# An experts' network with its first and third products in two float32r parts, and a shortened start

## The diff under test

In the experts' stage each float32 product by W1 and W3 becomes three float32r products: high part of x times high part of w, low times high, high times low. The parts are made anew for each tile: ScalarE copies W1, x and W3 into float32r tiles, VectorE subtracts for the low parts of W1 and x, and GpSimd for the low part of W3. The high part of W1 has two buffers; its low part and both parts of W3 have one. 71 tiles are run in place of 72. The addition of the last bias to the residual moves from between the experts' tiles into the routing stage, on GpSimd, and the last weights are loaded at the start of the last stage. In the first stage the angles and sines are made in four quarters, the last three inside the first groups; the loads have several semaphores in place of one; the loop over pairs of groups is unrolled; and SyncE loads the first four heads (48 DMAs) before it stores the last pair of groups.

```diff
 
 
+RING = 4
+Q_PARTS, K_PARTS = (0, 0, 1), (0, 1, 0)
+
+
+def load_head(sp, io, mem, s):
+    q_rows = io.q_parts.rearrange("s b f t -> s (b f) t")
+    k_rows = io.k_parts.rearrange("s b f t -> s (b f) t")
+    j = s % RING
+    for g in range(2):
+        for i, part in enumerate(Q_PARTS):
+            sp.dma_start(mem.qst[HALF * g + DK * i:HALF * g + DK * i + DK, j, :].bitcast(F32),
+                         q_rows[part, DK * s:DK * s + DK,
+                                SEQ // 2 * g:SEQ // 2 * g + SEQ // 2]).then_inc(mem.loaded[j], 16)
+        for i, part in enumerate(K_PARTS):
+            sp.dma_start(mem.kst[HALF * g + DK * i:HALF * g + DK * i + DK, j, :].bitcast(F32),
+                         k_rows[part, DK * s:DK * s + DK, :]).then_inc(mem.loaded[j], 16)
+
+
 def embed_and_project(nc, io, mem, sem):
 
...
+        angle_in, w_in, c_in = sem("a_angle_in"), sem("a_w_in"), sem("a_c_in")
+        x_in = [sem(f"a_x_in{i}") for i in range(3)]
+        X_LOADS = (0, GT), (GT, TPB), (TPB, TILES)
...
+            for pair in range(GROUPS // 2):
+                pair_of_groups(pair)
...
+            for dst, src in ((pos, io.pos), (denom, io.powers), (mem.rby, io.rby)):
+                sp.dma_start(dst[:], src).then_inc(angle_in, 16)
+            sp.dma_start(mem.ident[:], io.ident).then_inc(w_in, 16)
+            first, last = X_LOADS[0]
+            sp.dma_start(mem.xs[:, first:last, :], part_views(io.x)[:, first:last, :]).then_inc(x_in[0], 16)
+            for dst, src in ((wq, io.wq), (wk, io.wk), (wv, io.wv)):
+                sp.dma_start(dst[:], src).then_inc(w_in, 16)
+            for dst, src in ((bv, io.bv), (bq, io.bq), (bk, io.bk)):
                 sp.dma_start(dst[:], src).then_inc(c_in, 16)
-            sp.dma_start(mem.xs[:, 0:TPB, :], part_views(io.x)[:, 0:TPB, :]).then_inc(x_in, 16)
-            sp.dma_start(mem.xs[:, TPB:, :], part_views(io.x)[:, TPB:, :]).then_inc(x_in, 16)
+            for (first, last), there in zip(X_LOADS[1:], x_in[1:]):
+                sp.dma_start(mem.xs[:, first:last, :], part_views(io.x)[:, first:last, :]).then_inc(there, 16)
...
                                          parts[:, g, w, s, :, :].bitcast(F32)).then_inc(stored[g], 16)
 
-            run_rounds(sp, store, GROUPS // 2)
+            for pair in range(GROUPS // 2 - 1):
+                store(pair)
+
+
+            for j in range(2):
+                sp.wait_ge(stored[j], 2 * 64)
+            sp.wait_ge(ready0, 4)
+            for head in range(RING):
+                load_head(sp, io, mem, head)
+            store(GROUPS // 2 - 1)
             for j in range(2):
                 sp.wait_ge(stored[j], 4 * 64)
 
@@ -164,10 +197,15 @@
 
         @block.scalar
...
+            def sines(quarter):
+                tiles = slice(GT * quarter, GT * quarter + GT)
+                act.wait_ge(angles_ready, 2 * quarter + 1)
+                nc.scalar.activation(enc_v[:, tiles, :, 0], reduced, ACT.Sin).then_inc(enc_ready, 1)
+                act.wait_ge(angles_ready, 2 * quarter + 2)
+                nc.scalar.activation(enc_v[:, tiles, :, 1], turns, ACT.Sin).then_inc(enc_ready, 1)
+
+            sines(0)
+            act.wait_ge(c_in, 3 * 16)
 
             def copy_x(n, g):
...
+                        sines(n)
 
                     wait(act, p2, 2 * n - 2)
...
+            def angles(quarter):
+                wait(dve, enc_ready, 2 * quarter)
+                ch.link(v.tensor_tensor(angle, pos[:, GT * quarter:GT * quarter + GT].unsqueeze(2).to_broadcast([P, GT, P]),
+                                        denom[:, :].unsqueeze(1).to_broadcast([P, GT, P]), ALU.mult))
+                ch.link(v.tensor_scalar(turns, angle, 1 / two_pi, None, ALU.mult))
+                ch.link(v.tensor_scalar(turns, turns, magic, magic, ALU.add, ALU.subtract))
+                ch.link(v.scalar_tensor_tensor(reduced, turns, -c1, angle, ALU.mult, ALU.add))
+                ch.link(v.scalar_tensor_tensor(reduced, turns, -c2, reduced, ALU.mult, ALU.add))
+                ch.link(v.scalar_tensor_tensor(reduced, turns, -c3, reduced, ALU.mult, ALU.add))
+                v.tensor_scalar(reduced, reduced, in_range, -in_range, ALU.min, ALU.max).then_inc(angles_ready, 1)
+
+                dve.wait_ge(angles_ready, 2 * quarter + 1)
+                ch.link(v.tensor_scalar(turns, reduced, math.pi / 2, None, ALU.add))
+                ch.link(v.tensor_scalar(angle, turns, math.pi, None, ALU.is_gt))
+                ch.link(v.scalar_tensor_tensor(turns, angle, -two_pi, turns, ALU.mult, ALU.add))
+                v.tensor_scalar(turns, turns, in_range, -in_range, ALU.min, ALU.max).then_inc(angles_ready, 1)
 
             ch.link(v.tensor_scalar(scal[:, 1:2], red, 0.1, 1.0, ALU.mult, ALU.add))
             ch.link(v.scalar_tensor_tensor(scal[:, 2:3], blue, 0.05, scal[:, 1:2], ALU.mult, ALU.add))
...
+                for (first, last), there in zip(X_LOADS, x_in):
+                    if first == GT * (n - 1):
+                        dve.wait_ge(there, 16)
+                dve.wait_ge(enc_ready, 2 * min(n, QUARTERS))
+                v.tensor_tensor(x0[:, g], mem.xs[:, GT * (n - 1):GT * n, :],
...
+            encode(1, 0)
...
-                v.tensor_tensor(x0[:, g], mem.xs[:, ds(GT * (n - 1), GT), :],
-                                mem.enc[:, ds(GT * ((n - 1) % GT), GT), :], ALU.add).then_inc(x0_ready, 1)
-
...
+RUN_TILES = (TOP * TOKENS + NE * (P - 1)) // P
...
+            pool.wait_ge(S["bf_in"], 16)
+            for g in range(GROUPS):
+                some = mem.xs[:, GT * g:GT * g + GT, :]
+                nc.gpsimd.tensor_tensor(some, some, bf[:, :].unsqueeze(1).to_broadcast([P, GT, D]), ALU.add).then_inc(S["biased"], 1)
+            pool.wait_ge(S["biased"], GROUPS)
 
...
+        w1_high, w1_low = sb("m_w1_high", [P, 2, KD, HID], F32R), sb("m_w1_low", [P, KD, HID], F32R)
+        w3_high, w3_low = (sb(f"m_w3_{n}", [P, KD, HID], F32R) for n in ("high", "low"))
+        h, h3, hT = sb("m_h", [P, 2, HID]), sb("m_h3", [P, HID]), sb("m_hT", [P, HID])
         y = sb("m_y", [P, 2, D])
         first, third, turned, small = (ps(f"m_{n}", [P, 2, 512]) for n in ("first", "third", "turned", "small"))
...
+        ROUNDS = (RUN_TILES - 2) // 2
+
+        def tiles(eng, one):
+
+            def pair(r):
+                for j in range(2):
...
+            def low(n):
+                pool.wait_ge(S["w3_high"], n + 1)
+                e = pool.value_load(moe.expert[0:1, ds(n, 1)], min_val=0, max_val=NE - 1)
+                nc.gpsimd.tensor_tensor(w3_low[:], moe.w3[:, ds(e, 1), :, :].rearrange("p o k n -> p (o k) n"),
+                                        w3_high[:].bitcast(F32), ALU.subtract).then_inc(S["w3_low"], 1)
+
             for n in range(3):
                 fetch(n)
...
+            for n in range(RUN_TILES):
+                if n + 2 < RUN_TILES:
+                    low(n + 2)
+                if n + 4 < RUN_TILES:
+                    fetch(n + 4)
                 pool.wait_ge(S["y_out"], n + 1)
                 at = bass.IndirectOffsetOnAxis(ap=moe.target[:, n:n + 1], axis=0)
                 nc.gpsimd.indirect_dma_start(io.y_rows, at, y[:, n % 2, :], None).then_inc(stored[n % 2], 16)
...
+                return act.value_load(moe.expert[0:1, ds(n, 1)], min_val=0, max_val=NE - 1)
+
+            def high(e, n, w, part, used, before, done):
+
+                wait(act, S[used], n + 1 - before)
+                a(part, w[:, ds(e, 1), :, :].rearrange("p o k n -> p (o k) n"), ACT.Copy).then_inc(S[done], 1)
+
+            def activate(n, j):
                 act.wait_ge(S["product"], n + 1)
                 wait(act, S["hT_ready"], n - 1)
-                a(h[:, j], h1[:, j], ACT.Silu).then_inc(S["h_ready"], 1)
+                a(h[:, j], h[:, j], ACT.Silu).then_inc(S["h_ready"], 1)
...
+
+            def tile(n, r, j):
+                activate(n, j)
+                if exists(n + 2):
+                    e = expert_of(n + 2)
+                    high(e, n + 2, moe.w1, w1_high[:, j], "h1_ready", 2, "w1_high")
+                copy_h(n, j)
+                if exists(n + 2):
+                    copy_x(n + 2, j)
+                    high(e, n + 2, moe.w3, w3_high[:], "h3_ready", 1, "w3_high")
...
+            def low(e, n, j):
+                dve.wait_ge(S["w1_high"], n + 1)
+                wait(dve, S["h1_ready"], n)
+                v.tensor_tensor(w1_low[:], moe.w1[:, ds(e, 1), :, :].rearrange("p o k n -> p (o k) n"),
+                                w1_high[:, j].bitcast(F32), ALU.subtract).then_inc(S["w1_low"], 1)
+                dve.wait_ge(S["x_high"], n + 1)
+                v.tensor_tensor(x_low[:, j], small[:, 1 - j, 0:D].rearrange("p (k t) -> p k t", k=KD),
+                                x_high[:, j].bitcast(F32), ALU.subtract).then_inc(S["x_low"], 1)
+
+            def bias1(e, n, j):
                 dve.wait_ge(S["h1_ready"], n + 1)
...
+            def tile(n, r, j):
+                if exists(n + 1):
```

(145 more changed lines are left out.)

64 lines of the change are left out of this document (18 added, 46 removed).

## What the kernel has to compute

```python
# first block: position code (angles of yellow, sines and cosines), then the projections
pe = pe.at[:, 0::2].set(jnp.sin(ang))
pe = pe.at[:, 1::2].set(jnp.cos(ang))
x = x + pe[None]                                   # x: (2, 2048, 256)
Q, K, V = (x @ Wq.T + bq), (x @ Wk.T + bk), (x @ Wv.T + bv)
attn = softmax(Q @ K.T / scale * scale_matrix)
...
# last block: 8 experts, the 2 best for each token
gating = softmax(X @ Wg + bg)
h1 = einsum('bsd,edh->bseh', X, W1) + b1           # W1, W3: (8, 256, 512)
h3 = einsum('bsd,edh->bseh', X, W3) + b3
h = silu(h1 * h3)
expert_outputs = einsum('bseh,eho->bseo', h, W2) + b2
mixed = sum(topk_w[..., None] * topk_out, axis=2)
out = layernorm(X + mixed @ Wf + bf)
```

## Baseline

| what | us |
|---|---|
| median of three runs | 3554.44 (3548.93 to 3564.92) |
| profiled execution, its own time | 3562.14 |
| span in the profile | 3560.3 |
| busy over the span: PE, DVE, ACT, POOL | 3302.7, 2387.2, 1736.8, 405.0 |
| busy in 3250 to 3450 us, in the experts' tiles: PE, DVE, ACT, POOL | 200.0, 85.7, 51.9, 68.1 |
| first matmul of the kernel / first of the heads' search | 34.34 / about 147.8 |
| first matmul of the experts' tiles / last | 3067.6 / 3490.8 |

### Profiler output for the unedited kernel

The page is one execution under the profiler, slowest core; times in us unless marked ns, Lnnn a source line. Parts: engine busy times, 40 slices in busy tenths (PEclk is TensorE's granted clock), DMA queues, the critical chain, the costliest instruction groups (busy, mean ns, idle before and its releaser), DMA issues. The chain is left out here.

```text
span 3560.3 us, 52430 instructions
## 1 busy us (share of the span) xinstructions
PE 3302.7 (93%) x19604; PEld 2095.6 (59%) x19605; DVE 2387.2 (67%) x2796; ACT 1736.8 (49%) x3225; POOL 405.0 (11%) x473
## 2 busy tenths in 40 slices
PE   6699999999999999997996899999999996799996
PEld 3333333333333333324664899999999995566665
DVE  4588888888888888822798455555555554544445
ACT  3267777777777777763443222333223231322224
POOL 1000000000000000002221011111111111243331
PEclk9789999999999999977997999999999998799998
DMA  3701111111111111002000000000000001511114
GB/s 142 185 15 28 28 28 28 28 28 28 28 28 28 28 28 28 14 1 90 1 1 24 14 4 4 4 3 4 4 4 3 4 4 49 187 44 46 45 44 151
DMA packets 68475, 129.45 MB, mean 36 GB/s; under 512 B 12433, under 2 KB 42913, under 8 KB 64497
## 3 DMA queue, kind: packets, MB, share of 16 engines
q1 hardware_dynamic: 61232, 108.44, 12.7%
q0 software_dynamic: 7104, 19.17, 1.8%
HBM read 92.70 MB, written 36.70 MB: 36 GB/s over the span
## 5 line engine op out<-in xcount | busy, mean ns | idle before, releaser
L513 DVE TENSOR_REDUCE top<-search 128x2 f32<-128x1024 f32 x1024 | 1207.8, 1222 | 160.3 <-PE search L552 155.9
L499 ACT ACTIVATE probs<-scoresT 128x512 f32<-128x512 f32 x2048 | 1065.1, 602 | 355.9 <-PE scoresT L563 353.8
L563 PE MATMUL scoresT<-qst,kst 49*128 49x512 f32 x2048 | 761.8, 457 | 26.9 <-ACT probs L499 8.4
L563 PEld LDWEIGHTS scoresT<-qst,kst 49*128 49x128 f32 x2048 | 345.9, 189 | 682.7 <-ACT probs L499 595.5
L552 PE MATMUL search<-kst,qst 48*128 48x512 f32 x2048 | 632.0, 450 | 40.0 <-DMA kst<-k_parts 19.8
L577 PE MATMUL outT<-probs,vstage 128*32 128x512 f32 x4096 | 563.8, 623 | 1.2
L552 PEld LDWEIGHTS search<-kst,qst 48*128 48x128 f32 x2048 | 282.6, 190 | 78.7 <-DVE top L513 36.3
L460 POOL COPY vstage<-values 128x272 f32<-128x272 f32 x32 | 13.5, 424 | 1417.1 <-PE outT L577 1320.1
L577 PEld LDWEIGHTS outT<-probs,vstage 128*32 128x32 f32 x4096 | 82.6, 109 | 138.6 <-ACT probs L499 79.4
L1184 DVE COPY attn<-B 128x1024 f32<-128x1024 f32 x32 | 39.2, 1225 | 178.6 <-PE B L1341 178.6
L1719 ACT ACTIVATE m_h<-m_h 128x512 f32<-128x512 f32 x72 | 45.3, 629 | 197.7 <-DVE m_h L1750 197.7
(11 more groups left out here) (290 smaller groups left out, 5145.6 us busy)
## 6 DMA issues: line engine op xcount, KB each, us to landing
kst<-k_parts SPq DMA_DIRECT2D x192, 128.0 KB, 5.0
qst<-q_parts SPq DMA_DIRECT2D x192, 64.0 KB, 4.2
e_w<-in_L_ffn_W SPq DMA_DIRECT2D x3, 4096.0 KB, 27.8
q_parts<-parts SPq DMA_DIRECT2D x16, 512.0 KB, 3.1
k_parts<-parts SPq DMA_DIRECT2D x16, 512.0 KB, 4.8
back<-y_rows SPq DMA_DIRECT2D x16, 512.0 KB, 8.8
xs<-in_L_attn_x SPq DMA_DIRECT2D x2, 2048.0 KB, 14.0
x_rows<-xs SPq DMA_DIRECT2D x32, 128.0 KB, 1.7
```

Of the source, the lines that this page charges most:

```text
L499: nc.scalar.activation(probs[:, kt % RING, b], bank_of(("keys", s, QB * kt + b))[:], ACT.Exp).then_inc(p_ready, 1)
L513: v.reduce_max(both, bank_of(("search", s, i))[:], AX.X).then_inc(two_used, 1)
L563: nc.tensor.matmul(bank_of(what)[:], kst[HALF * g:HALF * g + STACK + 1, s % RING, P * kt:P * kt + P], qst[HALF * g:HALF * g + STACK + 1, s ...
```

## Expected

The prediction took TensorE in the experts' stage and the start's waits to set the time. Gains of 52 - 2 + 14.5 + 5 = 69.5 us, less about 1.5 us, made 68 us, so 3486 us, range 3462 to 3526 us.

## Timing with the edit

The kernel now needs 0.54% more time.

| | median us | lowest to highest | runs |
|---|---|---|---|
| before | 3555.57 | 3548.93 to 3564.92 | 4 |
| changed | 3576.16 | 3571.81 to 3580.37 | 4 |

The ratio is 1.0054, with a 95% interval of 1.0040 to 1.0069. The forecast was 3486 us. The profiled execution of the changed kernel took 3571.81 us, with a span of 3570.0 us.

A forecast was written before the change was run, and what follows sets the result against it.

The forecast's parts named there:

- Twelve float32r products at 0.23 us make 2.8 us: Experts' stage, TensorE: they replace about 3.4 us of W1 and W3 products, so the tile falls from 5.82 to about 5.15 us.
- VectorE at about 4.1 and ScalarE at about 3.9 us a tile: Experts' tile: busy time forecast for these two engines with the new splits and copies, each under 5.15 us.
- GpSimd is busy about 4.3 us a tile, under 5.15: Experts' tile: GpSimd's 2.0 us plus a split like the 2.35 us addition, so it does not bind.
- W3's low part comes just in time and hides: Experts' tile: ready some 3.5 us after the previous W3 product ends, needed about 1 us later, so hidden narrowly.
- The way to the other side: Experts' stage: splits slow each other, single W3 buffers chain to about 6.3 us a tile, 3566 us; slower given 0.03.
- the 16 us counted as gained elsewhere: Net gain outside the experts' tiles, set against their longer chain to reach 3566 us.
- The first wait falls from 34.3 to about 17 us: Kernel start: TensorE's wait for the chain of angles shrinks with a quarter of it and an earlier first load.
- The later quarters of angles give back 3 us: First stage: quarters queued before the evictions cost some 3 us, leaving 14 to 15 us of gain.
- The wait before the search shrinks by 5 us: Heads' search: its wait of 19.8 us was to shrink by only about 5 us.
- The price of the 48 loads: First stage, SyncE: loads ahead of the last store, at nearly 0.45 us of issue each, limit the heads' gain.
- About 1.5 us where GpSimd's additions disturb the routing: Routing stage: loss from GpSimd's early additions, about 1.5 us, subtracted from the forecast gain.

## Looking back

### Why the prediction was wrong

The main cause: the forecast had the experts' tile fall from 5.82 to about 5.15 us and the kernel gain 52 us there. The tile rose to 6.05 us, since GpSimd's queue became its limit, and the stage of the experts lost 9.4 us. GpSimd issues the indirect fetch and store of each tile and now also splits W3. Its issues took 1.78 and 1.38 us in place of 0.96 and 0.99, for they stand still when they start while VectorE works with two inputs in SBUF. With 2.41 us of split and 0.48 us between them they fill the 6.05 us. Two runs show both halves of this. Without GpSimd's split the tile took 5.18 us and the kernel 3527.1 us. Without VectorE's split of W1, with every instruction of GpSimd kept, the fetch fell to 0.97 and the store to 1.00 us, the tile took 5.36 us and the kernel 3535.8 us. The changed kernel takes 3576.2 us, so VectorE's split, with what it held up on GpSimd, costs some 40 us. The start lost another 9.6 us and the routing 5.9 us: with the old tiles put back alone the kernel still took 3573.7 us, above the kernel before.

Step by step:

- Twelve float32r products at 0.23 us make 2.8 us, and the tile falls to 5.15 us if nothing else binds: right. With GpSimd's split gone TensorE was busy in 300.00 of 300 us, at 5.18 us a tile, and the stage took 51.4 us less than before, where 50 were forecast. VectorE at about 4.1 and ScalarE at about 3.9 us a tile were no limit either: there they were busy 4.0 and 3.5 us.
- GpSimd is busy about 4.3 us a tile, under 5.15: this step failed. The sum took the durations of its DMA issues and of an addition from rows where VectorE did nothing in their way, 0.96 and 0.99 us for the issues. Beside the new split on VectorE they were 1.78 and 1.38 us, and the gaps between instructions add 0.48 us, which the sum left out. 6.05 us was measured. The gaps alone would not have done it: without VectorE's split the queue summed to 4.8 us with them.
- W3's low part comes just in time and hides: it did not. TensorE's product with it started about 0.86 us after the one before, where 0.46 us passed without GpSimd's split, and the product after it came another 0.4 us late. The estimate counted the copy and the split, and not that the split stands in GpSimd's queue behind the fetch and the store.
- The way to the other side was named: that the two splits slow each other and, with the single buffers of W3, make a chain of 6.3 us a tile, which leads to 3566 us; a slower kernel was given 0.03. VectorE's split did grow from 1.23 to about 1.71 us beside GpSimd's, which stayed at 2.4. But the chain was not the one found: ScalarE's copy of W3 was ready 1.7 us before GpSimd split it, and the same single buffers were in place when the tile took 5.36 us. That 3566 us lies near the 3576 measured is in part luck: the tile was shorter than 6.3 us (6.05), and the 16 us counted as gained elsewhere were not gained.
- The first wait falls from 34.3 to about 17 us: it fell to 21.3 us. Two of VectorE's steps of 0.43 us took 2.05 and 4.93 us, the second of them until GpSimd's fill of the heads' tile was over. The later quarters of angles give back 3 us: they gave back about 9. The third and fourth groups' transposes followed at 15.2 and 15.8 us in place of 11.2, since in VectorE's queue a group's encoding stands behind its own quarter of angles, and that quarter starts only after an earlier group's split and V addition (the third quarter at 40.27 us, the encoding at 47.42). At the last V product only 3.8 us of 13.0 were left.
- The wait before the search shrinks by 5 us: the sign was wrong, it grew from 19.8 to 33.1 us. The price of the 48 loads was nearly right, 24 us of issue where 0.45 us each makes 21.6, but not what came after: the last four stores took 13.7 us to issue in place of 2.8, and the stage ends with them. The search started at 157.3 us, 9.6 later than before; with the loads moved behind the stores it started at 145.0 us and the kernel took 3567.3 us.
- About 1.5 us where GpSimd's additions disturb the routing: 5.9 us. VectorE's comparisons of 256 columns took 1.99 to 2.45 us beside GpSimd's additions and 0.42 alone. Without the additions this stretch took 54.7 us, with them 61.1.

The collision has a rule. The Trainium skill, page "SBUF — State Buffer", section "Who interferes with whom", states that a VectorE instruction with two inputs in SBUF contends with a GpSimd instruction that reads SBUF, that the port pair which the two share is an exclusive lock, and that the order of issue decides who is blocked. The traces agree for GpSimd's splits and additions: VectorE's split of W1, begun inside GpSimd's split, took 1.75 us in place of 1.23 and ended 1.09 us after it. In one run the wait went on past the addition that came first: an operation of VectorE took 12.26 us in place of 0.43 and ended after the last of the eight additions, five of which had begun later than it. The same section infers that such a VectorE instruction does not stall the making of DMA descriptors on GpSimd. For the indirect DMA of this kernel the measurement says otherwise, and it decides: 0.97 us when it starts ahead of VectorE's split, 1.94 us when it starts just inside it. Which part of the issue stands still, the making of the descriptors or the reading of the row numbers from SBUF, these runs do not separate.

What stays open: the sum over the whole kernel. The old tiles put back alone moved the stage by 10.1 us and the median by 2.4; taking the additions out moved its stage by 6.4 us and the median the other way by 3.6. Runs of one kernel differ by 8 to 23 us, and the stretch behind the attention, which none of these edits touch, took 117.8 to 133.5 us with more or less of it at half clock; between the two profiles compared it fell by 15.5 us, which hides as much of the loss. So the parts of +9.6, +5.9 and +9.4 us are read from stages. Only the effect of the two splits is clear in the whole time too.

### What to carry to other kernels

Before work is given to GpSimd because its busy share is low, add up its queue for one round with the prices that hold beside VectorE's instructions with two SBUF inputs, its DMA issues too, and with the gaps between instructions. A queue that only issues DMAs is not idle capacity if the tiles hang on it. The same holds for SyncE: loads that are issued early are early only if nothing that closes the stage stands behind them in the queue. And when a piece of work is moved off a full engine's path, look at where it lands; here the additions went from a stage where GpSimd waited into one where VectorE was the path.

### What the hardware showed that was not expected

- An indirect DMA issue on GpSimd is held up by a VectorE instruction with two SBUF inputs only if it starts inside it. In the changed kernel 68 fetches began inside the split of W1 and ended 0.83 to 0.85 us after it, and 67 stores began inside the product of h and ended 0.86 to 0.88 us after it. Without GpSimd's split of W3, 34 fetches began ahead of VectorE's split, by up to 0.92 us, and each took its usual 0.97 us.
- A run of eight additions on GpSimd can keep VectorE out for much of its length, and how long differs from run to run: one operation of 256 columns took 12.26 us in one profile, while in four others several took 1.16 to 2.5 us each. What makes the difference is open.
- In a row of 56 DMA issues on SyncE (48 loads and 8 stores) the first three took 0.9 us each, the others up to the 52nd 0.45 to 0.55, and the last four 2.8 to 4 us each. No run separates the cause.
